# Attention operands loaded with 24 and 8 outer rows in place of 3, and products of 72 and 75 rows

**Profile.** The page is one execution under the profiler, slowest core; times in us unless marked ns, Lnnn a source line. Parts: engine busy times, 40 slices in busy tenths (PEclk is TensorE's granted clock), DMA queues, the critical chain, the costliest instruction groups (busy, mean ns, idle before and its releaser), DMA issues.

```text
span 292.1 us, 4845 instructions
## 1 busy us (share of the span) xinstructions
PE 257.6 (88%) x1379; PEld 100.2 (34%) x1379; DVE 218.2 (75%) x384; ACT 180.4 (62%) x351; POOL 108.1 (37%) x236
## 2 busy tenths in 40 slices
PE   7764883099999999999999999999999999898980
PEld 2441541022323232432433334233333433333560
DVE  2695494065888787989889889988998988763545
ACT  2334350566787867687776776777677678695041
POOL 4897370321001011066321344552117155324522
PEclk9686699558999999999999999999999999999798
DMA  4331133160111111110101121010102000000101
GB/s 108 108 109 77 77 125 123 52 198 2 61 39 66 42 46 56 33 77 19 68 27 57 33 88 49 33 66 20 68 12 103 17 1 2 4 1 0 36 2 36
DMA packets 13045, 15.64 MB, mean 54 GB/s; under 512 B 2529, under 2 KB 10722, under 8 KB 13026
## 3 DMA queue, kind: packets, MB, share of 16 engines
q1 hardware_dynamic: 12450, 15.15, 15.5%
q10 hardware_dynamic: 576, 0.26, 0.3%
HBM read 11.01 MB, written 4.19 MB: 52 GB/s over the span
## 4 chain that ended last, share of the span: by engine, by line
PE 72%; DMA 9%; DVE 8%; SPq 4%; ACT 3%; issue 3%; POOL 1%; POOLq 0%; DVEq 0%; ACTq 0%
PE psO L1274 20%; PE psB L1262 20%; PE psA L1243 17%; DMA q_scr<-qp 4%; DVE mx L933 4%; PE psM L1167 3%; PE psM L1173 3%; SPq L382 3%; DMA KS<-k_scr 3%; PE psA L1154 2%; PE psB L1396 1%; DVE er L996 1%; DMA x_all<-in_L_attn_x_dram 1%; PE psO L1186 1%; SPq L401 1%
## 5 line engine op out<-in xcount | busy, mean ns | idle before, releaser
L933 DVE TENSOR_REDUCE mx<-psA 128x2 f32<-128x1024 f32 x128 | 150.8, 1216 | 45.2 <-PE psA L1243 44.8
L784 ACT ACTIVATE pT<-psB 128x512 f32<-128x512 f32 x244 | 133.1, 597 | 41.2 <-PE psB L1262 40.4
L1262 PE MATMUL psB<-QS,KS 99*128 99x512 bf16 x244 | 94.7, 393 | 12.3 <-DMA QS<-mmT 11.9
L1243 PE MATMUL psA<-KS,QS 96*128 96x512 bf16 x256 | 90.7, 391 | 5.7 <-DMA KS<-k_scr 4.4
L1274 PE MATMUL psO<-pT,Vg 128*32 128x512 f32 x512 | 69.1, 611 | 0.4
L1262 PEld LDWEIGHTS psB<-QS,KS 99*128 99x128 bf16 x244 | 23.6, 98 | 92.0 <-ACT pT L784 57.3
L1243 PEld LDWEIGHTS psA<-KS,QS 96*128 96x128 bf16 x256 | 25.2, 100 | 28.7 <-DVE mx L933 6.2
L493 POOL TENSOR_TENSOR mm<-mx,one 128x16 bf16<-128x16 f32 x16 | 3.5, 217 | 43.2 <-DVE mx L933 43.2
L1274 PEld LDWEIGHTS psO<-pT,Vg 128*32 128x32 f32 x512 | 10.2, 108 | 21.8 <-issue 16.9
L532 POOL TENSOR_TENSOR Vg<-v_st,one 128x128 f32<-128x128 f32 x16 | 6.3, 399 | 28.0 <-PE psO L1274 28.0
L703 ACT ACTIVATE qf<-psO,vec 128x512 f32<-128x512 f32 x4 | 2.7, 687 | 18.0 <-DMA q_scr<-qp 13.4
(11 more groups left out here) (179 smaller groups left out, 293.8 us busy)
## 6 DMA issues: line engine op xcount, KB each, us to landing
QS<-q_scr SPq DMA_DIRECT2D x48, 96.0 KB
KS<-k_scr SPq DMA_DIRECT2D x16, 288.0 KB
q_scr<-qp SPq DMA_DIRECT2D x12, 128.0 KB, 2.3
k_scr<-kp SPq DMA_DIRECT2D x12, 128.0 KB, 2.3
x_all<-in_L_attn_x_dram SPq DMA_DIRECT2D x4, 256.0 KB, 3.4
out_dram<-out_sb SPq DMA_DIRECT2D x3, 256.0 KB, 4.0
QS<-mmT SPq DMA_DIRECT2D x16, 12.0 KB
out_dram<-out_sb SPq DMA_DIRECT2D x2, 128.0 KB, 1.8
```

The lines of the kernel that those rows point to most:

```text
L784: nc.scalar.activation(pT[:, n % 2, i, :], score_bank(n, i, last), ACT.Exp, scale=SCALE).then_inc(e_rdy, 1)
L933: nc.vector.tensor_reduce(out=mx[:, g % 2, c:c + 2], in_=psA[:, u, :, :], axis=AX.X, op=ALU.max).then_inc(a_max, 1)
L1243: score = nc.tensor.matmul(psA[:, u, j, :], QS[g][0:KMAX, h, P * t:P * (t + 1)], KS[g][0:KMAX, h, :], start=True, stop=True)
L1262: nc.tensor.matmul(score_bank(n, i, last), KS[g][0:KEXP, i, P * t:P * (t + 1)], QS[g][0:KEXP, i, :], start=True, stop=True).then_inc(b_rdy, 1)
```

**Starting point.**

- median of 3 runs: 294.55 us (294.25, 294.55, 294.76)
- span of the profiled execution, first to last instruction: 292.1 us
- the profiled execution's own time: not given apart from the three; median less span is 2.45 us
- TensorE busy: 257.6 us, 88% of the span
- VectorE busy: 218.2 us, 75%
- ScalarE busy: 180.4 us, 62%
- GpSimd busy: 108.1 us, 37%
- mean granted TensorE clock: 0.932
- loads of q: 48 DMAs of 96 KB
- loads of k: 16 DMAs of 288 KB

**Reference program.**

```
x = x + layernorm(attention(layernorm(x)))
x = x + layernorm(ffn(layernorm(x)))
```

**Modification.** It reorders the rows. Row 24i + 3d + c of QS now holds part i, column d of q, for all three c; row 24i + 3d + j of KS holds part j, column d of k, for all three i. The same 9 pairs of parts meet for each column. load_q becomes one DMA for 72 rows whose source steps over 24 rows and repeats each three times. load_k becomes three DMAs of 24 rows each, whose source steps over 8 columns and, within each, over 3 parts. For each group there are 4 DMAs as before, of the same bytes.

The zero rows 72 to 95 go: the products for maxima have 72 rows (96 before), those for exponentials 75 (99 before), with the maxima at rows 72 to 74. The constant -1 is written by one memset for each KS[g] over rows 64 to 74, ahead of the loads, which then overwrite rows 64 to 71. That leaves 4 memsets, all on GpSimd, in place of 10 there and 2 on VectorE. SP waits for all four of them ahead of the first load. rstd_x(1) on GpSimd moves behind the last of them.

```diff
-    KMAX = 96
-    KEXP = KMAX + PARTS
+    KEXP = ROWS + PARTS
+    PAD = 64
...
             def load_q(b, g):
-                q_src = q_scr[ds(b, 1), :, :, GH * g:GH * (g + 1), :]
+                src = q_scr[ds(b, 1), :, :, GH * g:GH * (g + 1), :]
+                sp.dma_start(QS[g][0:ROWS, :, :].rearrange("p h n -> p (h n)"),
+                             src.rearrange("a i d h n -> (a i d) (h n)").unsqueeze(1)
+                             .broadcast_to([PARTS * D, PARTS, GH * T])).then_inc(ld[g], 16)
+
+            def load_k(b, g):
+                src = k_scr[ds(b, 1), :, :, GH * g:GH * (g + 1), :]
                 for i in range(PARTS):
                     r = PARTS * D * i
-                    sp.dma_start(QS[g][r:r + PARTS * D, :, :].rearrange("p h n -> p (h n)"),
-                                 q_src[:, i:i + 1, :, :, :].rearrange("a i d h n -> a (i d) (h n)")
-                                 .broadcast_to([PARTS, D, GH * T])).then_inc(ld[g], 16)
-
-            def load_k(b, g):
-                k_src = k_scr[ds(b, 1), :, :, GH * g:GH * (g + 1), :]
-                sp.dma_start(KS[g][0:ROWS, :, :].rearrange("p h n -> p (h n)"),
-                             k_src.rearrange("a i d h n -> a (i d) (h n)")
-                             .broadcast_to([PARTS, PARTS * D, GH * T])).then_inc(ld[g], 16)
+                    sp.dma_start(KS[g][r:r + PARTS * D, :, :].rearrange("p h n -> p (h n)"),
+                                 src.rearrange("a j d h n -> (a d) j (h n)")).then_inc(ld[g], 16)
...
-                sp.wait_ge(s_padp, (1, 4, 7, 10)[g])
-                if g == 0:
-                    sp.wait_ge(s_padv, 2)
+                sp.wait_ge(s_pad, NG)
                 load_q(0, g)
...
-            pad(QS[0][64:KMAX, :, :], 0)
+            pad(0)
             rstd_x(0)
...
             for g in range(1, NG):
-                pad(QS[g][64:KMAX, :, :], 0)
-                pad(KS[g][64:KMAX, :, :], 0)
-                pad(KS[g][KMAX:KEXP, :, :], MINUS_ONES)
-                if g == 2:
-                    rstd_x(1)
-                    pool.wait_ge(x_rs, 2)
+                pad(g)
+            rstd_x(1)
+            pool.wait_ge(x_rs, 2)
...
-            pad(KS[0][64:KMAX, :, :], 0)
-            pad(KS[0][KMAX:KEXP, :, :], MINUS_ONES)
...
-                score = nc.tensor.matmul(psA[:, u, j, :], QS[g][0:KMAX, h, P * t:P * (t + 1)],
-                                         KS[g][0:KMAX, h, :], start=True, stop=True)
+                score = nc.tensor.matmul(psA[:, u, j, :], QS[g][0:ROWS, h, P * t:P * (t + 1)],
+                                         KS[g][0:ROWS, h, :], start=True, stop=True)
```

More of the change, by code:

```diff
@@ L173, in sandwich_kernel @@
         s_warm = sem("s_warm")
-        s_padp = sem("s_padp")
-        s_padv = sem("s_padv")
+        s_pad = sem("s_pad")
         s_wt = sem("s_wt")
@@ L209, in sandwich_kernel @@
         ld = [sem(f"ld{g}") for g in range(NG)]
-        LW = PARTS + 1
+        LW = 1 + PARTS
         vg_rdy = sem("vg_rdy")
@@ L397, in load_q @@
             def load_q(b, g):
-                q_src = q_scr[ds(b, 1), :, :, GH * g:GH * (g + 1), :]
+                src = q_scr[ds(b, 1), :, :, GH * g:GH * (g + 1), :]
[4 more added lines that the diff above has]
+                src = k_scr[ds(b, 1), :, :, GH * g:GH * (g + 1), :]
                 for i in range(PARTS):
                     r = PARTS * D * i
-                    sp.dma_start(QS[g][r:r + PARTS * D, :, :].rearrange("p h n -> p (h n)"),
-                                 q_src[:, i:i + 1, :, :, :].rearrange("a i d h n -> a (i d) (h n)")
-                                 .broadcast_to([PARTS, D, GH * T])).then_inc(ld[g], 16)
-            def load_k(b, g):
-                k_src = k_scr[ds(b, 1), :, :, GH * g:GH * (g + 1), :]
-                sp.dma_start(KS[g][0:ROWS, :, :].rearrange("p h n -> p (h n)"),
-                             k_src.rearrange("a i d h n -> a (i d) (h n)")
-                             .broadcast_to([PARTS, PARTS * D, GH * T])).then_inc(ld[g], 16)
+                    sp.dma_start(KS[g][r:r + PARTS * D, :, :].rearrange("p h n -> p (h n)"),
+                                 src.rearrange("a j d h n -> (a d) j (h n)")).then_inc(ld[g], 16)
             def put_maxima(n, g):
                 sp.wait_ge(m_tak, n + 1)
-                sp.dma_start(QS[g][KMAX:KEXP, :, :].rearrange("p h n -> p (h n)"),
+                sp.dma_start(QS[g][ROWS:KEXP, :, :].rearrange("p h n -> p (h n)"),
                              mmT[:, :]).then_inc(m_in, 16)
@@ L534, in v_group @@
                                         ALU.mult).then_inc(vg_rdy, 1)
[L536 to L543, removed]
             def split_maxima(n, g):
@@ L558, in split_maxima, with pad @@
                                         ALU.subtract).then_inc(m_p2, 1)
-            pad(QS[0][64:KMAX, :, :], 0)
+            def pad(g):
+                nc.gpsimd.memset(KS[g][PAD:KEXP, :, :].rearrange("p h n -> p (h n)").bitcast(u32),
+                                 MINUS_ONES).then_inc(s_pad, 1)
+                pool.wait_ge(s_pad, g + 1)
+            pad(0)
             rstd_x(0)
@@ L898, in split_first @@
                                         ALU.subtract).then_inc(p2, 1)
-            def pad(ap, value):
-                nc.vector.memset(ap.rearrange("p h n -> p (h n)").bitcast(u32), value)\
-                    .then_inc(s_padv, 1)
             nc.vector.memset(warm[:, :], 0.0).then_inc(s_warm, 1)
```

**Estimate beforehand.** Loads of q and k on three of 16 DMA engines were taken to bound the start, not the later tiles. Span 292.1 less 4.4 + 11.4 + 4.0 gives 272.3, plus 2.45 is 274.7 us; range 272 to 281.

**Effect.** New time over old: 0.9338, so faster.

The changed kernel takes 277.54 us, the median of 4 executions (274.06 to 280.19), against 294.65 us for the kernel before on the same chip. The ratio is 0.9338, with a 95% interval of 0.9297 to 0.9379. The ratio leaves out the two longest executions (279.14 and 280.19), which the median contains. The profiled execution took 275.95 us, with a span of 274.2.

The account below looks back on a forecast made before the run.

Parts of the forecast that it names:

- The number of engines: Loads of q and k: three DMA engines become 12 and 8, 207 GB/s, 2.9 us a group set by SP's issuing.
- The first group: Ahead of the lead stage: TensorE's wait for the first k load goes, 4.4 us.
- The stall: Ahead of the first exponentials: ScalarE's wait for a late q_scr write, and TensorE's idling behind it, go; 11.4 us.
- The clock: First two tiles of exponentials run at clock 1.00 in place of 0.50: 4.0 us (3.6 to 4.5).
- The products, the memsets, the later elements: Products with fewer rows, fewer memsets, and loads of later batch elements, already hidden: 0 us.
- The end: From the last copy out of psO to the last instruction; the forecast's sum has no term for it.
- The 2.45 us around the span: Median of the runs above the profiled span of 292.1 us, taken as unchanged and added: 2.45 us.
- the unspread loads: Rival on the loads: engines don't follow the outer dimension, share stays 0.19, 294.5 us; chance 0.04.
- the uncovered products: Rival on the products: odd heights make weight loads wait, up to 96 ns each, 324 us; chance 0.03.
- a wait that shrinks but stays: Rival on the stall: too few engines or slow issuing leave part of it, 278 to 287 us; chance 0.14.

Follow-up runs that it names:

- the two mixed kernels: Kernel before with only head group 0 loaded in the new order: 291.5 us; with only groups 1 to 3 in the new order: 283.56 us.
- the pair of halves: Changed kernel's rows and memsets with the old loads: 295.31 us; its new loads with the old 96 and 99 rows and 12 memsets: 274.88 us.
- the stall that was kept warm: Kernel before, its stall left in, with TensorE multiplying a tile of zeros 50 times through most of it: 291.86 us.

**Why the prediction was right.**

274.7 was forecast, in a range of 272 to 281; the ratio puts the kernel at 275.1 (0.9338 x 294.65) and the median at 277.54. The steps add up as forecast for the most part, and the sum is 19.8 us against 17.9 of span: 0.4 less from the first group, 0.3 more from the stall, 0.2 less from the clock, and 1.6 lost at the end. Step by step:

- **The number of engines.** Right in effect: the rate rose from 78 to 157 GB/s, and the two mixed kernels and the pair of halves show that the loads carry everything. The size of a DMA is not what did it: the old q loads had 96 KB each, as the new k loads have. The trace has no row for each engine, so 12 and 8 are not shown, only that it is many more than three. The size of this step was wrong: I took 207 GB/s, and with it SP's issuing as the pace. At 157 a group of 576 KB needs 3.8 us and at 141 it needs 4.2, while SP issued a group every 3.0 (23.13 to 26.11, as to 29.09). So the loads, and not SP, were the slower, and the next two steps pay for it.
- **The first group, 4.4 us.** 4.0 measured, but not in the way I wrote. I had the load land by 25.2, ahead of TensorE at 25.68, and the wait gone. It landed at 25.97, and TensorE waited 3.0 us, for it was ready at 23.04. Its k projection began 1.75 us earlier and took 1.02 us in place of 1.91, at clock 1.00, where it ran at 0.60 before (23 to 26). It began earlier because VectorE's normalising of element 1 took 1.11 us in place of 3.22. What failed in this step is the landing: the last k load took 3.56 us, where I allowed 2.3 to 2.8. That TensorE would be the next to be late was wrong too, and that the term still came out within 0.4 us is partly luck.
- **The stall, 11.4 us.** 11.7 measured. The write landed at 38.56, not at 36.6: the margin of 1.8 us that I had found was used up, and ScalarE began 0.27 us after TensorE's projection. The write was issued 1.4 us later than I had it and took 2.89 us to land in place of 2.3. Most of the 1.4 is one write before it, which took SP 1.60 us in place of 0.6. The chain puts that down to a cast of ScalarE's that ended at 34.54, but the cast was for element 2, and the parts of element 1 that were being written had all been made by 29.43. A queue that was full behind loads slower than SP's pace fits, against my "with the queue hardly filling"; the profile has no row for it. In the second profile the landing at 39.2 was late enough to open a gap of 1.8 us.
- **The clock, 4.0 us.** 3.84 measured, and shown to be the clock by the stall that was kept warm. "Nothing if the clock should fall all the same" was the right condition, and I gave it too little room: it fell in the changed kernel's second profile, and in that of the kernel with VectorE's normalising moved.
- **The products, the memsets, the later elements: 0.** 0 measured: 197.2 us both times, 75 rows as long as 99, and no gain of the rows alone. One thing was missed: rstd_x(1), moved, brought the large memset beside the cast of kp, which cost 0.9 us on the path to the first load, by the run with the memset moved again.
- **The end.** I took it as unchanged. In the first profile it took 1.6 us more, since the clock was at half for longer there; in the second it took 24.5 us, as before the change. The same two lengths show in runs that load as before: 24.5 with the rows alone, 26.0 with the stall kept warm.
- **The 2.45 us around the span.** This term was set wrong: it compares the median with the span of an execution whose own time was not given. Where a run has both, they differ by 1.7 to 2.0 us (275.95 and 274.2 here), so the same sum would give about 274.1.

Of the rivals, the unspread loads and the uncovered products fall. The first, a wait that shrinks but stays, is what the second profile shows in small: 1.82 us of TensorE ahead of the first exponentials, and half clock behind it.

**What to carry to other kernels.**

Look at the DMA share during a stretch in which one kind of transfer runs alone: a share that is a small whole number of sixteenths, over the whole stretch, as 0.19 was here, points to a transfer that uses that many engines, and the outer dimension of its access pattern is the first thing to change. A write that lands late behind such loads can be charged to a third engine; follow the wait back to what that engine had queued before it. Where a stall's removal also restores the clock, price that by itself, and then look at what small gaps are left, for the gain is only kept if the clock does not fall after them. Before an end or a start that differs by a microsecond or two between two profiles is put down to a change, look whether it also differs between two profiles of the same kernel.

**What the runs showed of the hardware that was not expected.**

- A busy DMA engine moved less when more of them were at work: three ran at 26 GB/s each (share 0.19, 78 GB/s), 8 at 19.6 (0.50, 157 GB/s), and 10.7 in the mean at 15.9 (0.67, 170 GB/s), where an unchanged load took 11.65 us in place of 7.90. Whether memory, the repeated rows or the way in is shared, or whether the three engines of that load also had the new ones to serve, was not tried.
- The clock at the first exponentials differs between executions of one program: 1.00 after a gap of 0.61 us of TensorE, half after one of 1.82 in the next profile. A single profile of a kernel with such a gap does not tell its usual time.
- A GpSimd memset beside a VectorE cast made the cast 1.55 us in place of 0.43.
